# Spacing GpSimd's scatters, and GpSimd adding expert results at the end, in an attention and expert block

### What is the reference?

```python
x = x + attention(layernorm(x))          # x: 2048 tokens x 128; linear attention, causal, 16 heads of 64
y = layernorm(x)
logits = y @ gate_w                      # 8 experts
top_w, top_idx = top_k(logits, 2)
top_w = softmax(top_w)
h = gelu(y @ w1[e] + b1[e])              # 128 -> 512, for each expert e
out_e = h @ w2[e] + b2[e]                # 512 -> 128
x = x + sum over the two experts e of a token of top_w[e] * out_e
```

### What does the change do?

The row scatters of a segment no longer follow the attention's normalisation four at a time: each waits for its own group of the next segment (`ROWS_AT`). In the experts, the row scatters of the last two units and the result scatters of the first 14 blocks are put in a fixed order against the blocks done (`LATE_ROWS_AT`, `RESULTS_AT`). At the end, for tiles 2 and 3, GpSimd adds the two results and VectorE adds that sum to the residual.

```diff
-SPREAD = ((0, 4), (4, 8))
+ROWS_AT = ((0, 2), (1, 3), (2, 5), (3, 6), (4, 7), (5, 9), (6, 10), (7, 11))
+RESULTS_AT = {3: (0, 1), 4: (2,), 8: (3, 4), 9: (5,), 10: (6, 7), 11: (8,), 12: (9, 10), 13: (11,), 14: (12, 13)}
+LATE_ROWS_AT = {1: ((NU - 2, 2),), 2: ((NU - 2, 3),), 5: ((NU - 1, 0), (NU - 1, 1)), 6: ((NU - 1, 2),), 7: ((NU - 1, 3),)}
+PACED = 14
...
+            def rows_paced(i, c):
+
+                for m, groups in ROWS_AT:
+                    if groups // NG == c:
+                        pool.wait_ge(st_ok, i * GROUPS + groups)
+                        rows_out(i - 1, m)
+
...
+                    if i >= 1:
+                        rows_paced(i, c)
                     normalise(i, c)
                     if i == NS - 1 and c == 2:
                         root(NS - 1)
-                    if i >= 1 and c < len(SPREAD):
-                        for m in range(*SPREAD[c]):
-                            rows_out(i - 1, m)
 
             def results_out(b):
-                pool.wait_ge(z_ok, b + 1)
+                if b >= PACED:
+                    pool.wait_ge(z_ok, b + 1)
...
-            for m in range(4):
-                rows_out(NS - 1, m)
-            second_rows(NS)
-            for b in range(3):
+            rows_out(NS - 1, 0)
+            rows_out(NS - 1, 1)
+            for k in range(1, PACED + 1):
+                pool.wait_ge(z_ok, k)
+                for u, m in LATE_ROWS_AT.get(k, ()):
+                    rows_out(u, m)
+                for b in RESULTS_AT.get(k, ()):
+                    results_out(b)
+                if k == 2:
+                    second_rows(NS)
+            for b in range(PACED, NB):
                 results_out(b)
-            for m in range(4):
-                rows_out(NS, m)
-            for b in range(3, NB):
-                results_out(b)
+            for k in range(NS // 2, NS):
+                pool.wait_ge(zin_in[k], 32)
+                pool.tensor_tensor(zin[:, 0, k * SC:(k + 1) * SC, :], zin[:, 0, k * SC:(k + 1) * SC, :],
+                                   zin[:, 1, k * SC:(k + 1) * SC, :], ALU.add).then_inc(pair_ok, 1)
...
             def add_results(k):
 
+                tile = acc[:, k * SC:(k + 1) * SC, :]
+                if k >= NS // 2:
+                    dve.wait_ge(pair_ok, k - NS // 2 + 1)
+                    dve.tensor_tensor(tile, tile, zin[:, 0, k * SC:(k + 1) * SC, :], ALU.add).then_inc(out_ok, 1)
+                    return
                 dve.wait_ge(zin_in[k], 32)
-                tile = acc[:, k * SC:(k + 1) * SC, :]
                 dve.tensor_tensor(tile, tile, zin[:, 0, k * SC:(k + 1) * SC, :], ALU.add).then_inc(sum_ok, 1)
                 dve.wait_ge(sum_ok, k + 1)
                 dve.tensor_tensor(tile, tile, zin[:, 1, k * SC:(k + 1) * SC, :], ALU.add).then_inc(out_ok, 1)
```

More of the change, by code:

```diff
@@ L308, in moe_block @@
         z_ok = sem("z_ok")
+        pair_ok = sem("pair_ok")
         sum_ok = sem("sum_ok")
```

### What does the profiler show before the change?

The page is one execution under the profiler, slowest core; times in us unless marked ns, Lnnn a source line. Parts: engine busy times, 40 slices in busy tenths (PEclk is TensorE's granted clock), DMA queues, the critical chain, the costliest instruction groups (busy, mean ns, idle before and its releaser), DMA issues.

```text
span 416.6 us, 10808 instructions
## 1 busy us (share of the span) xinstructions
PE 370.9 (89%) x4167; PEld 333.6 (80%) x4167; DVE 243.7 (59%) x692; ACT 159.4 (38%) x374; POOL 121.0 (29%) x120
## 2 busy tenths in 40 slices
PE   1899999999988999998899999879996699999930
PEld 0677999888976988897798889769896699999920
DVE  5689685788765577885457688643653213323215
ACT  2674223573212357421135651210342245565610
POOL 4012111120253112025311200551234623555530
PEclk9999999999999999999899999997997869999985
DMA  8741533240001000001100007002433245676329
GB/s 254 215 172 41 201 122 123 115 146 2 14 30 38 8 2 0 2 14 31 37 10 0 2 4 200 31 30 67 138 113 116 85 152 156 182 204 204 113 58 248
DMA packets 32752, 38.34 MB, mean 92 GB/s; under 512 B 4115, under 2 KB 25008, under 8 KB 31680
## 3 DMA queue, kind: packets, MB, share of 16 engines
q1 hardware_dynamic: 27232, 31.62, 24.4%
q0 software_dynamic: 2272, 4.46, 3.1%
q10 hardware_dynamic: 3200, 1.58, 1.5%
HBM read 22.63 MB, written 15.47 MB: 91 GB/s over the span
## 4 chain that ended last, share of the span: by engine, by line
PE 80%; DVE 6%; another core or an unknown queue 4%; DMA 3%; issue 3%; ACT 1%; POOL 1%; ACTq 0%; POOLq 0%; DVEq 0%
PE ps L1186 9%; PE ps L1374 8%; PE ps L1359 8%; PE ps L1193 8%; PE ps L1148 7%; PE ps L1165 7%; PE ps L1221 7%; PE ps L1060 5%; PE ps L1062 5%; PE ps L1061 5%; PE ps L1213 3%; PE ps L1105 3%; DMA zin<-zbuf 2%; PE ps L1346 1%
## 5 line engine op out<-in xcount | busy, mean ns | idle before, releaser
L435 POOL TENSOR_TENSOR on<-tcs,rden 128x1024 f32<-128x1024 f32 x16 | 30.4, 1902 | 156.5 <-DVE rden L775 156.5
L589 ACT ACTIVATE os<-ps 128x260 f32<-128x260 f32 x64 | 24.9, 389 | 126.2 <-PE ps L1193 111.6
L630 ACT ACTIVATE hT<-ps,b1t 128x128 f32<-128x128 f32 x156 | 45.3, 368 | 48.0 <-PE ps L1359 33.4
L762 DVE TENSOR_TENSOR state<-ps,state 128x260 f32<-128x260 f32 x64 | 27.4, 428 | 46.7 <-ACT os L589 43.1
L1374 PE MATMUL ps<-w_sb,hT 128*128 x312 | 44.5, 288 | 7.4 <-issue 5.4
L995 DVE TENSOR_SCALAR z<-ps,yb 128x128 f32<-128x128 f32 x39 | 13.7, 351 | 61.9 <-issue 25.9
L495 POOL DMA_INDIRECT zbuf<-z,yb x39 | 38.0, 974 | 38.6 <-issue 20.5
L1374 PEld LDWEIGHTS ps<-w_sb,hT 128*128 128x128 f32 x312 | 40.5, 203 | 8.5 <-issue 8.5
L1186 PE MATMUL ps<-vcs,am 128*64 128x65 f32 x1024 | 44.8, 229 | 1.1 <-issue 1.1
L752 DVE TENSOR_TENSOR am<-ps,pair 128x1024 f32<-128x1024 f32 x32 | 38.9, 1215 | 10.3 <-issue 7.0
L1359 PE MATMUL ps<-xb,w1b 128*128 128x128 f32 x312 | 44.3, 289 | 0.0
(11 more groups left out here) (135 smaller groups left out, 623.9 us busy)
## 6 DMA issues: line engine op xcount, KB each, us to landing
w1b<-in_L_ffn_w SPq DMA_DIRECT2D x39, 256.0 KB
ybuf<-blank SPq DMA_DIRECT2D x8, 1152.0 KB, 4.6
yb<-ybuf SPq DMA_DIRECT2D x39, 72.0 KB
w_sb<-in_L_ffn_w SPq DMA_DIRECT2D x8, 256.0 KB, 4.2
x_sb<-in_L_attn_x SPq DMA_DIRECT2D x4, 256.0 KB, 6.2
pair<-c_pair SPq DMA_DIRECT2D x16, 64.0 KB, 1.9
zin<-zbuf SPq DMA_DIRECT2D x4, 256.0 KB, 5.5
zin<-zbuf ACTq DMA_DIRECT2D x4, 256.0 KB, 6.1
```

The costliest lines, as they stand in the source:

```text
L435: pool.tensor_tensor(on[:, c % 2, :, :], tcs[:, c % 2, :, 0:DH], rden[:, c % 2, :, None].broadcast_to([P, H, DH]), ALU.mult).then_inc(on_o ...
L630: act.activation(hT[:, b % 2, f, :], ps[:, b % 2 * 2 + f // 2, f % 2 * P:f % 2 * P + P], ACT.Gelu, bias=b1t[:, f, b:b + 1]).then_inc(h_ok, 1)
```

### How long did it take before?

| | |
|---|---|
| time, median of 3 runs | 417.13 us (416.18 to 418.95) |
| the profiled execution's own time | 418.57 us |
| its span | 416.6 us |
| TensorE matmul busy | 370.9 us (89%) |
| VectorE busy | 243.7 us (59%) |
| ScalarE busy | 159.4 us (38%) |
| GpSimd busy | 121.0 us (29%) |

### What was expected?

The prediction took TensorE to be the bound in the attention and at the start of the experts. From 417.1 us it took 15 us (attention 10, experts 5) and added 0.6 us at the end: about 403 us, range 395 to 413.

### Did it help?

The kernel now needs 4.4% less time.

The kernel with the change took 399.47 us (median of 10 runs, 397.67 to 400.71) against 417.43 us for the kernel before (median of 10 runs, 416.03 to 419.58): a ratio of 0.956, with a 95% interval of 0.953 to 0.959. The profiled execution took 399.87 us, with a span of 397.6 us.

What follows compares the result with a forecast made beforehand.

Steps and rivals of the forecast that it cites:

- The reading that density starves the other engines: Attention and early experts: scatters issued 0.30 us apart starve the other engines; scatters 0.92 us apart late in the experts don't.
- The spacing that it counted on: Attention: row scatters paced to one per group, about 2 us, a density taken not to starve the other engines.
- Attention: 10 us estimated: Three attention segments: pacing the row scatters was to give back 10 us.
- the three large pieces of the chain of waits: Attention: breaks of 3.72, 3.73 and 3.01 us behind scatter bursts, put down to an unknown queue.
- a quarter of them taken off: About a quarter of the four breaks' 14.1 us, attention and early experts, was work TensorE did in between.
- a small allowance for the rest: Shorter gaps and slow matrix products beside the other bursts; no size of its own given.
- Experts: 5 us estimated: First 14 expert blocks: mixing row and result scatters, still up to two per block, was to give back 5 us.
- End: 0.6 us more forecast: Last tile: additions of 1.29 us on GpSimd and 0.69 us on VectorE replace two of 0.69 us, 0.6 us more.
- The risk named, late loads for the first expert blocks: Third unit's last row scatter, at group 11, lands too late for the first expert block; some 422 us with starving unchanged.

### Why was the prediction right, and where its sizes were off?

The prediction was 403 us, with a range of 395 to 413 us; measured were 399.47 us. The direction and the cause were right, and three sizes were off, two of them cancelling in part.

**Main cause.** The gain comes from breaking up GpSimd's bursts of four row scatters in the attention. With that part of the change alone the kernel took 397.94 us where the kernel before took 414.55 us in the same set of runs, which is 16.6 us, and TensorE was then busy for all but 0.01 us of each of the first two attention segments of 67.4 and 68.4 us. With the rest of the spacing kept, but the same scatters put back into bursts of four at other groups, 11.0 us were lost again (405.50 against 394.48 us), and breaks in TensorE's work for which the profile names no reason came back from the third scatter of a burst on. So 11.0 us are shown to come from the density. The rest lies mostly in the third segment (66.3 us before, 61.0 us with the scatters back in bursts), where TensorE had run at 1.2 GHz for 6.7 us before; that the bursts' old place caused it is not shown.

**The reading that density starves the other engines** was taken from scatters 0.92 us apart, late in the experts, that left no breaks. It was right for the attention. The spacing that it counted on, one scatter in about 2 us, came about for half of them only: two pairs in each segment stayed back to back. That pairs cost nothing was not foreseen and was luck. That it does not take the rows' traffic was not part of the prediction either; a kernel with four extra scatters a segment whose indices were all out of bounds was as slow in the attention as one whose extra scatters moved rows (207.9 us both in the traces, against 194.9 us without them), and by the medians, 404.51 and 407.15 us, at most 2.6 us faster. By the Trainium skill, page SBUF — State Buffer, section "SBUF: two separate sides", only the port pair of VectorE and GpSimd and the ports of the DMAs are contended for, and TensorE waits for no one there. No run here looks at ports. What the trace of the bursts put back shows is that TensorE alone was not the one held: ScalarE took up a result 2.7 us after the matmuls that made it had ended, on no releaser that the profile knows.

**Attention: 10 us estimated, 17.1 us in the traces** (212.4 to 195.3 us in the three segments). The step that failed is the pricing by the three large pieces of the chain of waits (3.72, 3.73 and 3.01 us), a quarter of them taken off, with a small allowance for the rest. The other bursts cost as well without such a piece: matmuls issued in small lots count as busy for longer, and 3.3 and 6.7 us at 1.2 GHz stood behind two of the bursts. The length of a whole segment against the busy time that its matmuls need at their best would have shown it.

**Experts: 5 us estimated, 5.8 us in the traces**, and 3.5 us where the two orders were compared on the same runs. The term was about right. Four pieces of 3.0 to 3.9 us are still in the chain, waits of VectorE behind the bursts of three and four that the change left among the first blocks.

**End: 0.6 us more forecast, 3.4 us measured.** The sum of durations was right as far as it went: an addition of GpSimd takes 1.25 and 1.37 us instead of VectorE's 0.69 us, and the last addition ends 0.7 us later after the last scatter. The other 2.7 us is GpSimd's closing drain, which I had left out. It ended 5.88 us after GpSimd's last operation before the change (400.67 + 0.97 us to 407.52 us) and 5.89 us after it with the change (390.14 + 1.37 us to 397.40 us). Before, it was hidden behind the reading back of the results; with GpSimd's additions it ended 2.8 us after SyncE had seen the last store land, and set the end. Without these additions, and with all the spacing kept, the kernel took 394.48 us, 0.951 of the kernel before instead of 0.956. The Trainium skill, page VectorE: DVE Perf Modes, section "The DRAIN you can't avoid", tells of DRAINs at the edges of a program, on all five engines, that take a constant 12 ns or so. Whether it means the drains of the program's closing line is not shown here; those took 153 ns on ScalarE, 730 ns on VectorE, and 7.07 and 7.30 us on GpSimd, and the measurement decides.

**The risk named, late loads for the first expert blocks,** for which the prediction gave 422 us without a sum, came about on a small scale: the third unit's last scatter now starts at 270.29 us, the load that waited for it is in the chain, and TensorE waited for it once:

```profile
278.12 0.33 PE L1309 MATMUL ps<-ident,yb 128*128 128x128 f32 x1 [0.55 <-DMA yb<-ybuf]
```

That is 0.55 us against the 17.1 us that the spacing gave in the attention.

### What carries over to other kernels?

Look at how the scatters of GpSimd stand to each other, not only at what they take on GpSimd: in the attention three or four in a row held up engines that had nothing to do with them, single ones and pairs did not. Price such a stall by the length of the whole stage against the time that its bounding engine needs, since late issue and a lower clock hide in "busy". And give GpSimd no work in the last 6 us of a program: its closing drain comes after it and may end the program, whatever the work itself takes.

### What did the runs show of the hardware?

- Bursts of three or four scatters, 0.30 us apart, slowed the issue of TensorE in the attention, and held ScalarE, from the third scatter on; in the burst shown the matmuls then came in lots of one to five with breaks of 0.26 to 0.49 us, and ScalarE took up a result 2.7 us late. Early in the experts VectorE was held in the same way (2.9 us at 298.19 us). With the rows' bytes taken away the loss stays for the most part: 13.0 us in the attention for three bursts with and without them, in one trace each. What is shared is not shown by any run here.
- A burst has no fixed price: six bursts of four cost 11.2 us in the attention's windows, three extra bursts 13.0 us, with 3.3 and 10.0 us of the granted clock at 0.50. Two bursts of three among the expert blocks left TensorE idle for no more than 0.28 us.
- GpSimd's closing drain ended 5.9 us after its last operation, a scatter before the change (5.88 us) and an addition after it (5.89 us).
- The granted clock fell to 0.50 (1.2 GHz) for 26.8 us of the kernel before, behind breaks in TensorE's work, and stayed at 1.00 through all the matmuls after the change, though breaks of up to 1.78 us were left in the experts.
